# A two-layer edge convolution on one core: layer 1's destination lines spread by TensorE, x added in place in a ring of eight, and three of SyncE's transfers issued by ScalarE

**Profile.** The page is one execution under the profiler, slowest core; times in us unless marked ns, Lnnn a source line. Parts: engine busy times, 40 slices in busy tenths (PEclk is TensorE's granted clock), DMA queues, the critical chain, the costliest instruction groups (busy, mean ns, idle before and its releaser), DMA issues.

```text
span 1179.3 us, 21929 instructions
## 1 busy us (share of the span) xinstructions
PE 945.0 (80%) x5805; PEld 778.4 (66%) x5805; DVE 819.9 (70%) x2276; ACT 597.3 (51%) x1630; POOL 747.1 (63%) x705
## 2 busy tenths in 40 slices
PE   1558789999998988899755998888788988887862
PEld 1345577777777767777644886667676767776752
DVE  6755777788878778776622487777687787668652
ACT  0246878888888888788710233232232322233320
POOL 4877777777777777771004776666666666766234
PEclk9988989999999999899955798787886887778755
DMA  1233678778787877776554589898999998898786
GB/s 37 75 84 81 146 176 204 206 206 206 207 200 188 206 201 202 176 206 155 153 133 134 136 192 222 231 225 213 223 228 229 225 229 220 212 230 225 202 214 165
DMA packets 342941, 218.23 MB, mean 185 GB/s; under 512 B 30967, under 2 KB 320864, under 8 KB 342816
## 3 DMA queue, kind: packets, MB, share of 16 engines
q1 hardware_dynamic: 324000, 178.24, 59.1%
q0 software_dynamic: 18816, 38.57, 13.3%
HBM read 139.25 MB, written 77.41 MB: 184 GB/s over the span
## 4 chain that ended last, share of the span: by engine, by line
SPq 25%; POOL 24%; issue 15%; PE 14%; DMA 12%; ACT 5%; DVE 3%; POOLq 0%; ACTq 0%; DVEq 0%
POOL e_x L558 12%; SPq L503 12%; POOL e_x L551 10%; DMA b_rows<-e_rows 4%; PE psum L850 3%; SPq L439 3%; SPq L500 3%; DMA out<-w_out 2%; DMA e_x<-in_x,src_cols 2%; PE psum L858 2%; ACT e_n L610 2%; SPq L453 2%; POOL w_out L574 1%; PE psum L955 1%; SPq L502 1%
## 5 line engine op out<-in xcount | busy, mean ns | idle before, releaser
L558 POOL DMA_INDIRECT e_x<-h_rows,src_cols x196 | 209.6, 1069 | 148.9 <-DMA h_rows<-w_out 94.5
L850 PE MATMUL psum<-w_win,w_oh 113*128 113x128 f32 x1568 | 250.8, 311 | 45.9 <-ACT w_out L590 21.8
L850 PEld LDWEIGHTS psum<-w_win,w_oh 113*128 113x128 f32 x1568 | 229.6, 224 | 54.2 <-issue 29.4
L551 POOL DMA_INDIRECT e_x<-in_x,dst_idx x196 | 195.5, 998 | 73.2 <-issue 58.3
L558 POOL DMA_INDIRECT e_x<-in_x,src_cols x196 | 203.7, 1039 | 59.7 <-issue 59.4
L858 PE MATMUL psum<-e_same,e_m 128*128 128x136 f32 (+2 forms) x1168 | 199.3, 322 | 0.0
L858 PEld LDWEIGHTS psum<-e_same,e_m 128*128 128x128 f32 x1168 | 176.1, 227 | 26.7 <-issue 24.8
L595 ACT ACTIVATE e_v<-psum 128x512 f32<-128x512 f32 x98 | 58.5, 597 | 247.5 <-PE psum L850 114.7
L694 DVE TENSOR_SCALAR w_rel<-w_win,group_neg 112x4 f32<-112x4 f32 x196 | 56.4, 288 | 146.7 <-DMA w_win<-b_rows 145.7
L697 DVE TENSOR_TENSOR w_oh<-node_iota,w_rel 112x512 f32<-112x512 f32 x196 | 140.8, 719 | 6.8
L749 DVE BATCH_NORM_STATS2 n_stats<-e_x 128x6 f32<-128x128 f32 x392 | 80.4, 278 | 61.3 <-DMA e_x<-in_x,src_cols 60.2
(11 more groups left out here) (151 smaller groups left out, 1622.9 us busy)
## 6 DMA issues: line engine op xcount, KB each, us to landing
w_win<-b_rows SPq DMA_DIRECT2D x784, 56.4 KB
e_line<-dst_lines SPq DMA_DIRECT2D x98, 288.0 KB, 5.4
b_rows<-e_rows SPq DMA_DIRECT2D x98, 258.0 KB, 3.9
h_rows<-w_out SPq DMA_DIRECT2D x98, 256.0 KB
e_x<-in_x SPq DMA_DIRECT2D x97, 256.0 KB, 6.2
out<-w_out SPq DMA_DIRECT2D x97, 256.0 KB, 5.4
e_x<-in_x,dst_idx POOLq DMA_INDIRECT x196
e_x<-in_x,src_cols POOLq DMA_INDIRECT x196
```

Source lines behind the costliest of these rows:

```text
L551: pool.indirect_dma_start(e_x[:, slot, 0, k, :], None, table, bass.IndirectOffsetOnAxis(dst_idx[:, g * K + k:g * K + k + 1], 0)).then_inc( ...
L558: pool.indirect_dma_start(e_x[:, slot, 1, k, :], None, table, bass.IndirectOffsetOnAxis(src_cols[:, g * K + k:g * K + k + 1], 0)).then_inc ...
L850: last = nc.tensor.matmul(b_p[:, j, :], w_oh[0:W + 1, w % RH, j, :], w_win[0:W + 1, w % RW, j, 0:D], start=True, stop=True)
```

**Starting point.**

| | us |
|---|---|
| median of 3 runs | 1172.53 |
| lowest and highest | 1172.47, 1175.74 |
| the profiled execution, its own time | 1181.15 |
| its span (first to last instruction) | 1179.3 |

**Task.**

```python
def _edge_conv(x, src, dst, W1, b1, W2, b2):
    x_i = x[dst]
    x_j = x[src]
    h = jnp.concatenate([x_i, x_j - x_i], axis=-1)
    m = _leaky(h @ W1 + b1) @ W2 + b2
    return jax.ops.segment_sum(m, dst, num_segments=N_NODES)

h = jnp.maximum(_layernorm(x), 0.0)
h = _leaky(_layer_norm(_edge_conv(h, src, dst, W1_0, b1_0, W2_0, b2_0), g_0, b_0))
h = _leaky(_layer_norm(_edge_conv(h, src, dst, W1_1, b1_1, W2_1, b2_1), g_1, b_1))
return x + h
```

**Patch.** In layer 1 the destination line is no longer repeated by the DMA. Ahead of layer 0, VectorE cuts each destination into its high part (shifted right by 8) and its low 8 bits, ScalarE casts both to bfloat16, and SyncE stores them to a table `dst_parts`. In layer 1 SyncE loads two rows of 576 bfloat16 numbers for a group, and TensorE multiplies them by a stationary of two rows, 256 and 1: two matmuls of 288 columns put the whole line on all 128 partitions, in two PSUM banks that layer 1 does not use otherwise. `same` then compares in two halves, from PSUM.

The loads of x go into a ring of eight (`x_ring`: the four of `e_x`, the three of `w_out`, and `e_zs`). GpSimd adds in place, and the output is stored from the same buffer. ScalarE issues the loads of x, the stores of the output and, in layer 1, the stores of the rows.

```diff
+        x_ring = [e_x[:, c, 0, :, :] for c in range(RX)] + [w_out[:, c, :, :] for c in range(RO)] + [e_zs[:, :].rearrange("p (k d) -> p k d", k=K)]
+        RQ = RX + RO + 1
...
             def load_line(l, b):
-                need(sp, same_made[l], b - RB + 1)
+                need(sp, same_made[0] if l == 0 else line_spread, b - RB + 1)
...
+                else:
+                    sp.dma_start(line_parts(b), part_dram[:, b * K:(b + 1) * K, :].rearrange("h k c -> h (k c)")).then_inc(line_in[b % RB], 16)
...
+            sp.wait_ge(parts_cast, 1)
+            for h in range(2):
+                halves = part_dram[h, :, :].rearrange("(p a) c -> p a c", a=2)
+                for a in range(2):
+                    sp.dma_start(halves[:, a, :], part_rows[h][:, a * P:a * P + WIDE]).then_inc(parts_out, 16)
...
-                for w in windows(s - R1 - 6):
-                    sp.wait_ge(nodes_raised, w + 1)
-                    store_nodes(sp, 1, w)
-                for w in windows(s - R1 - 4):
-                    if w < RX:
-                        sp.wait_ge(i_normed, GROUPS)
-                    else:
-                        sp.wait_ge(nodes_raised, w - RX + 1)
-                    load_nodes(sp, e_x[:, w % RX, 0, :, :], w, x_in[w % RX])
...
-                if active(s - R1):
-                    store_rows(1, s - R1)
...
-                    pool.wait_ge(x_in[w % RX], 16 * uses(w, RX) + loads_of(w) - 16)
-                    if w >= RO:
-                        pool.wait_ge(stored[1][w % RO], 16 * uses(w - RO, RO))
-                    pool.tensor_tensor(w_out[:, w % RO, :, :], t_ring[w % RT], e_x[:, w % RX, 0, :, :], ALU.add).then_inc(nodes_raised, 1)
+                    pool.wait_ge(x_in[w % RQ], 16 * uses(w, RQ) + loads_of(w) - 16)
+                    pool.tensor_tensor(x_ring[w % RQ], t_ring[w % RT], x_ring[w % RQ], ALU.add).then_inc(nodes_raised, 1)
...
+            for s in range(STEPS[1] + 1):
                 t, y, n, u = s - 2, s - 3, s - R1, s - R1 - 4
+                for w in windows(s - R1 - 6):
+                    act.wait_ge(nodes_raised, w + 1)
+                    store_nodes(act, 1, w)
                 for w in windows(u)[0:1]:
                     raise_nodes(w)
+                if active(n):
+                    store_rows(act, 1, n)
...
+                for w in windows(s - R1 - 3):
+                    load_x(w)
...
             def same(l, m):
+                    dve.wait_ge(line_spread, m + 1)
+                    for h in range(2):
+                        last = nc.vector.tensor_tensor(e_same[:, m % RM, 2 * h:2 * h + 2, :], b_line[h].rearrange("p (k c) -> p k c", k=2),
...
                 if active(s):
+                    pe.wait_ge(line_in[s % RB], 16 * in_layer(1, s, RB, GROUPS))
+                    need(pe, same_made[1], s)
+                    for h in range(2):
+                        last = nc.tensor.matmul(b_line[h], part_weights[:, :], line_parts(s)[:, h * 2 * WIDE:(h + 1) * 2 * WIDE], start=True, stop=True)
+                    last.then_inc(line_spread, 1)
```

More of the change, by code:

```diff
@@ L59, in build @@
     b_dram = nc.dram_tensor("b_rows", [SLOTS + P, D + 1], F32, kind="Internal").ap()
+    part_dram = nc.dram_tensor("dst_parts", [2, EDGE_TILES, WIDE], BF16, kind="Internal").ap()
     starts_dram = nc.dram_tensor("starts", [STARTS], I32, kind="Internal").ap()
@@ L161, in build @@
         MASKS = 9
-        CONSTS = 8
+        CONSTS = 10
         COLS_MADE = 2
@@ L208, in build @@
         RT = 4
+        part_weights = sb("part_weights", [2, P], BF16)
         e_m = sb("e_m", [P, RM, K, D])
@@ L235, in build @@
         xi_in = [sem(f"xi_in{k}") for k in range(RX)]
[L236 to L241, removed]
+        xj_in = [sem(f"xj_in_{k}") for k in range(RX)]
+        line_in = [sem(f"line_in_{k}") for k in range(RB)]
+        rows_out = [sem(f"rows_out_{k}") for k in range(RP)]
+        win_in = [sem(f"win_in_{k}") for k in range(RW)]
+        x_in = [sem(f"x_in{k}") for k in range(RQ)]
+        stored = [[sem(f"stored{l}_{k}") for k in range((RO, RQ)[l])] for l in range(2)]
+        parts_cut, parts_cast, parts_out, line_spread = sem("parts_cut"), sem("parts_cast"), sem("parts_out"), sem("line_spread")
         stats_made, sums_made, gaps_made, vars_made = sem("stats_made"), sem("sums_made"), sem("gaps_made"), sem("vars_made")
@@ L251, in build @@
         rows_summed, rows_made, last_set = sem("rows_summed"), per_layer("rows_made"), sem("last_set")
-        count_in = [[sem(f"count_in{l}_{k}") for k in range(RC)] for l in range(2)]
+        count_in = [sem(f"count_in_{k}") for k in range(RC)]
         m_finished, squared = sem("m_finished"), sem("squared")
@@ L263, in flat @@
             return bank[:, :, :].rearrange("p a b -> p (a b)")
+        b_line = [flat(b)[:, 0:2 * WIDE] for b in (psum[1], psum[2])]
         def wait_apart(eng, semaphore, value):
@@ L430, in uses, with in_layer @@
             return g // ring + 1
+        def in_layer(l, g, ring, total):
+            return uses(g, ring) + (len(range(g % ring, total, ring)) if l == 1 else 0)
         def need(eng, semaphore, count):
@@ L450, in store_nodes @@
         def store_nodes(eng, l, w):
-            first, signal, rows = w * COLS, stored[l][w % RO], w_out[:, w % RO, :, :]
+            first = w * COLS
+            signal, rows = (stored[0][w % RO], w_out[:, w % RO, :, :]) if l == 0 else (stored[1][w % RQ], x_ring[w % RQ])
             if l == 0 or first + COLS <= N:
@@ L459, in all_stored, with line_parts, store_rows @@
         def all_stored(l, slot):
-            return 16 * len(range(slot, NODE_GROUPS, RO)) + (16 if l == 1 and slot == (NODE_GROUPS - 1) % RO else 0)
+            ring = (RO, RQ)[l]
+            return 16 * len(range(slot, NODE_GROUPS, ring)) + (16 if l == 1 and slot == (NODE_GROUPS - 1) % ring else 0)
+        def line_parts(b):
+            return e_line[0:2, b % RB, :, :].rearrange("p k c -> p (k c)").bitcast(BF16)[:, 0:K * WIDE]
         def windows(u):
             return range(2 * u, 2 * u + 2) if active(u) else ()
+        def store_rows(eng, l, r):
+            eng.wait_ge(rows_made[l], r + 1)
+            eng.dma_start(b_dram[r * COLS:(r + 1) * COLS, :].rearrange("(k p) d -> p k d", p=P),
+                          e_rows[:, r % RP, :, :]).then_inc(rows_out[r % RP], 16)
         def sp_fast(sp):
@@ L659, in scalar_fast, with load_x @@
                     take_nodes(w)
-            for s in range(STEPS[1]):
+            def load_x(w):
+                if w >= RQ:
+                    act.wait_ge(stored[1][w % RQ], 16 * uses(w - RQ, RQ))
+                elif w < RX:
+                    act.wait_ge(i_normed, GROUPS)
+                elif w < RX + RO:
+                    act.wait_ge(stored[0][w - RX], all_stored(0, w - RX))
+                else:
+                    act.wait_ge(hid_made[0], GROUPS)
+                load_nodes(act, x_ring[w % RQ], w, x_in[w % RQ])
+            for s in range(STEPS[1] + 1):
                 t, y, n, u = s - 2, s - 3, s - R1, s - R1 - 4
+                for w in windows(s - R1 - 6):
+                    act.wait_ge(nodes_raised, w + 1)
+                    store_nodes(act, 1, w)
                 for w in windows(u)[0:1]:
                     raise_nodes(w)
+                if active(n):
+                    store_rows(act, 1, n)
                 if active(y):
@@ L700, in same @@
             def same(l, m):
-                dve.wait_ge(line_in[l][m % RB], 16 * uses(m, RB))
+                if l == 0:
+                    dve.wait_ge(line_in[m % RB], 16 * uses(m, RB))
                 need(dve, y_summed[l], m - RM + 1)
-                if l == 1 and m < RM:
-                    dve.wait_ge(y_summed[0], GROUPS)
+                if l == 1:
+                    if m < RM:
+                        dve.wait_ge(y_summed[0], GROUPS)
+                    dve.wait_ge(line_spread, m + 1)
+                    for h in range(2):
+                        last = nc.vector.tensor_tensor(e_same[:, m % RM, 2 * h:2 * h + 2, :], b_line[h].rearrange("p (k c) -> p k c", k=2),
+                                                       dst_cols[:, m * K + 2 * h:m * K + 2 * h + 2].unsqueeze(2).to_broadcast([P, 2, WIDE]),
+                                                       ALU.is_equal)
+                    last.then_inc(same_made[1], 1)
+                    return
                 nc.vector.tensor_tensor(e_same[:, m % RM, :, :], e_line[:, m % RB, :, :],
@@ L1061, in _ @@
             nc.scalar.activation(run_counts[:, :], psum[6][0:PAIRS, 0:2, :].rearrange("p a b -> p (a b)"), ACT.Copy).then_inc(counts_made, 1)
+            act.wait_ge(parts_cut, 1)
+            nc.scalar.activation(part_rows[0][:, :], dst_hi[:, :], ACT.Copy)
+            nc.scalar.activation(part_rows[1][:, :], dst_lo[:, :], ACT.Copy).then_inc(parts_cast, 1)
             act.wait_ge(flag_made, 1)
```

51 lines of the change are left out of this document (31 added, 20 removed).

**Effect.** Faster: a run takes 5.9% less time than it did.

The changed kernel takes **1107.8 us** (median; 1106.54 to 1111.51), the kernel before 1174.13 us beside it: a ratio of **0.9405** (95% interval 0.9368 to 0.9443). The forecast was 1112 in a range of 1083 to 1153. The total came out near the forecast; its terms did not, and the reason given for the largest one fell.

The account below looks back on a forecast made before the run. The prediction took SyncE's issuing to bound layer 1, the DMA engines close behind. Terms 4 - 54 - 10 = -60 us took the profiled 1181.15 to 1121, and the median 1172.53 to 1112 us, range 1083 to 1153.

Parts of the forecast that it names:

- start (twelve steps): Layer 1, 637 to 690 us: TensorE nearly full at clock 0.70, so about six steps add 0.68 each, +4 us.
- 36 steps: Layer 1's main stretch: each step falls from 10.49 to 9.0 us, -54 us in all.
- tail: Layer 1, 1096 to 1179 us: last windows come every 6.7 instead of 7.9 us over eight steps, -10 us.
- SyncE is what ends last: Layer 1's steps: SyncE's issuing fills 10.78 us a step and bounds; 2.95 us come off its queue.
- What is late next is the DMA: Layer 1's steps after the change: 8.51 us of DMA work at a share of 0.95 gives 9.0 us a step.
- keeps 6.9 us of work: GpSimd in layer 1's steps: 2.2 us a step of waiting for stores goes, 6.9 us of work remains.
- Rival 4: Layer 1's steps all free up to 8.28 us as in early steps: -80 us, 1085 us; chance 0.13.
- The compares: VectorE in layer 1: two halves from PSUM, 0.48 us each, together 0.97 against 1.06 before: no net effect.
- VectorE's stretched time: VectorE in layer 1: 0.3 us a step that the compare lost beside GpSimd's additions would not come back.
- rival 2: ScalarE's queue becomes the bound in layer 1 if issues pass 1.46 us each: about 1205 us, slower; chance 0.11.
- Rival 1: DMA engines already bound layer 1 at share 0.90, so only fewer bytes count: 9.46 us a step, 1135 us; chance 0.20.
- Rival 3: TensorE's clock stays at 0.81 in layer 1: about 10.4 us a step, 1170 us; chance 0.06.

Follow-up runs that it names:

- The ring alone: Against the kernel before, only the ring of eight with x added in place; SyncE issues everything, line by DMA: 1171.6 us, ratio 0.985.
- the spread alone: Against the changed kernel, ring of four, three output buffers and SyncE's issuing put back; TensorE still repeats the line: 1147.5 us, ratio 0.978 to before.

**Why the prediction was right, and where it was wrong.**

| term | predicted, us | measured, us |
|---|---|---|
| layer 1 begins | 0 | 632.65 - 637.14 = -4.5 |
| start (twelve steps) | +4 | 102.1 - 81.0 = +21.1 |
| 36 steps | -54 | 301.8 - 377.5 = -75.7 |
| tail | -10 | 70.2 - 83.6 = -13.4 |
| sum | -60 | -72.5 |

The profiled spans differ by the same, 1179.3 - 1106.8 = 72.5, the medians by 66. The first step lies anywhere from 626.7 to 636.9 in the kernels of the experiments, so -4.5 is within layer 0's scatter.

*SyncE is what ends last: right.* The ring alone leaves SyncE full and the step at 10.27; ScalarE's issues take it from 9.01 to 8.38 beside the spread, and from 10.27 to 8.29 without it.

*"What is late next is the DMA", 9.0 us: wrong, and this is the largest term.* It treated the share of 0.95 as a limit; the kernel without the spread runs at 1.04, with a step of 8.29. The share is also not a fixed amount of work: the line's removal lowered it by 1.9 us a step in the spread alone, twice the 0.93 priced from the earlier trace rows.

*GpSimd "keeps 6.9 us of work": the step that hid the true next bound.* It counted busy time alone. The gaps between gathers, 0.30 each, belong to its round, and 6.9 + 1.1 is 8.0 already. The early steps, which I read as "the engines can go faster", hold one such round without a wait for stores, 694.86 to 703.03, which is 8.17; in the next one GpSimd does wait, 4.52 us, so the mean of 8.28 over three steps is near this bound partly by chance. Rival 4 had the size of the steady term, -80 for -75.7, without the reason.

*The start, +4: wrong by 17.* It added the spread's own time at half clock and took the clock of 0.70 as given. The clock fell to 0.50 because of the spread's two rows, and the earlier trace rows has a matmul of one row, L870, but nothing to price it by; so TensorE's whole work there slowed. The pair of matmuls itself takes 0.66 us at the lower clock (at 656.27), as priced with 0.68: over twelve steps 8 of the 21 us. All three kernels with a spread of two rows take 100.5 to 102.1 for these steps; all three without the spread, 80.3 to 83.1; the two with 128 rows and four gathers, 77.7 and 78.5 (71.3 and 74.4 with three gathers). My statement that PE's clock goes with its work failed here: 53.00 busy of 53.00 us, at 0.50.

*The compares: right.* One form, never stretched, 0.44 us for the 0.48 priced:

```profile
L743 DVE TENSOR_TENSOR e_same<-psum,dst_cols x98: 440/444/452, 634.0 to 1038.6; 128x288 f32<-128x288 f32 x98
```

The rule of the Trainium skill that the prediction names (SBUF — State Buffer, "Who interferes with whom") held for them. In the changed kernel only 10 of the 98 run beside an addition; in the kernel with the compares ahead of e_m 80 of 98 do, and none takes more than 451 ns.

*VectorE's stretched time: asked for the compares alone.* Their 0.3 us a step did not come back, as the prediction says. But it did not ask which other instruction would then run beside the additions, and priced VectorE with nothing. It was e_m, which has two operands in SBUF. The last number but one of each line is its mean, in ns: before, in the change, in the kernel without the spread and in the spread alone:

```profile
L830 DVE SCALAR_TENSOR_TENSOR e_m<-e_hidT 128x512 f32<-128x512 f32 x39 | 41.2, 1055 | 1.3
L875 DVE SCALAR_TENSOR_TENSOR e_m<-e_hidT 128x512 f32<-128x512 f32 x36 | 83.2, 2311 | 1.2
L866 DVE SCALAR_TENSOR_TENSOR e_m<-e_hidT 128x512 f32<-128x512 f32 x34 | 82.9, 2437 | 1.2
L870 DVE SCALAR_TENSOR_TENSOR e_m<-e_hidT 128x512 f32<-128x512 f32 x31 | 28.8, 929 | 1.1
```

It is not the compares' move to PSUM that does this: the third kernel compares from SBUF and has it too, and the fourth compares from PSUM and does not have it. In the second and third, GpSimd goes round without a pause, and its additions run beside e_m in every regular step, as at 972.65 above.

*ScalarE: right.* Its issues have these durations (ns, min/median/max), so that a step's five take 2 x 0.45 + 2 x 0.52 + 0.43 = 2.4 us for the 2.9 assumed; rival 2 needed 1.46 each, which one load of x alone reaches (1.58, into `e_zs`):

```profile
L468 ACTq DMA_DIRECT2D out<-e_x x49: 388/518/775, 717.5 to 1096.8; - x49
...
L453 ACTq DMA_DIRECT2D e_x<-in_x x49: 374/449/775, 693.6 to 1089.7; - x49
...
L489 ACTq DMA_DIRECT2D b_rows<-e_rows x49: 378/427/1240, 656.1 to 1070.0; - x49
```

*Rival 1, the bytes: half right.* Fewer bytes make SyncE's issues quicker, worth 1.26 us a step while SyncE bounds (the spread alone). Once ScalarE issues, they are worth at most 0.1 (8.29 with the line, 8.19 with the spread of 128 rows). *Rival 3, the mixed clock*, did not come true: the steady part has 0.89 for 0.81. The start and the slow groups have a lower clock, 0.50 and 0.82, but with TensorE busy throughout and not by waits; 128 rows in the spread take both away.

So 1107.8 lies near 1112 by luck, twice. Two errors, 22 us too little gain in the steps and 17 too little loss in the start, nearly cancel; with the tail and layer 0 the sum is 12.5 short. And the forecast took off 8.6 because the profiled execution of before lay that far above its median, while that of the change lies 0.7 above its own: from one profiled execution to the other, 1121 was forecast and 1108.5 measured. The spread as it was made costs the change 0.020 of before's time, some 24 us (0.941 against 0.920 without it); with 128 rows, 0.915, the kernel is better than both of the pair, and whether the spread then gains anything over none is open, since the intervals meet.

**What to carry to other kernels.**

Add up each engine's round with its own gaps, not its busy time, before saying what is late next; and don't count as work the time for which an instruction is held up by a neighbour: here e_m took 0.69 or 2.65 us. A queue that issues without a pause can be the bound even where its engine counts as idle, and giving part of it to an engine with time left can be worth more than taking the bytes away. A matmul that is small in rows may cost more in the clock than in its own time: look at the granted clock of the stretch it is put in.

**What was not expected of the hardware.**

The granted clock stood at 0.50 through 53 us in which TensorE was busy without a gap (x190 matmuls), with matmuls of two rows among them, and at 0.86 when the same matmuls had 128 rows: 102.1 and 77.7 us for the same twelve steps. Some matmuls of one and three rows (the zeros, the bias) are in both, so it is not known what they cost; no run changed them. The share of the DMA engines passed 1: 1.04 at 284 GB/s. And GpSimd's gathers, 0.94 us at the shortest, took 1.14 on average in the steady part (1.08 before); what holds them up was not tested.
